# Where eight small shared-expert units stand relative to a loop over sixteen routed experts

**Profiler page.** One profiled execution on the slowest core, in us unless ns is written; L12 is line 12 of the kernel. 1 busy time (PEld: TensorE's weight loads), 2 busy tenths in 40 slices (PEclk: granted clock), 3 DMA queues, 4 the chain that ended last, 5 costly groups with the idle time before them and its releaser, 6 DMA issues.

```text
span 403.2 us, 6465 instructions
## 1 busy us (share of the span) xinstructions
PE 338.2 (84%) x1912; PEld 229.7 (57%) x1912; DVE 264.8 (66%) x700; ACT 163.2 (40%) x271; POOL 118.2 (29%) x216
## 2 busy tenths in 40 slices
PE   3976989989896768899899989979944669999990
PEld 3444868878785644566566556657623325665550
DVE  4051599969978797777697778776267633544447
ACT  1555234361311012576656667657760402222101
POOL 3227439560207314111202120002003740232313
PEclk9995999999999695799999999999975668999996
DMA  5800000027993441123312221159750222232037
GB/s 171 325 0 2 1 0 2 0 111 320 190 208 81 99 98 33 28 61 72 77 37 67 59 62 36 26 189 408 138 207 29 108 86 67 74 94 78 28 95 248
DMA packets 25349, 40.47 MB, mean 100 GB/s; under 512 B 5197, under 2 KB 20376, under 8 KB 24686
## 3 DMA queue, kind: packets, MB, share of 16 engines
q1 hardware_dynamic: 23790, 36.51, 31.5%
q0 software_dynamic: 1536, 3.68, 2.5%
HBM read 18.54 MB, written 9.70 MB: 70 GB/s over the span
## 4 chain that ended last, share of the span: by engine, by line
PE 62%; DVE 22%; issue 4%; ACT 4%; POOL 3%; DMA 2%; SPq 1%; POOLq 0%; DVEq 0%; ACTq 0%
PE psum L1276 10%; PE psum L1210 9%; PE psum L1303 8%; PE psum L1430 7%; PE psum L1290 7%; DVE mx L831 4%; PE psum L1447 3%; PE psum L1259 3%; PE psum L1221 3%; PE psum L1446 3%; PE psum L1148 2%; PE psum L1314 2%; PE psum L1412 1%; DVE bn L695 1%; DMA lngb<-in_lngb 1%
## 5 line engine op out<-in xcount | busy, mean ns | idle before, releaser
L831 DVE TENSOR_REDUCE mx<-psum 128x2 f32<-128x512 f32 x128 | 85.9, 688 | 23.5 <-PE psum L1276 22.7
L1276 PE MATMUL psum<-bands,qT 128*128 128x512 f32 x128 | 62.1, 510 | 9.8 <-DVE mx L831 7.4
L581 ACT ACTIVATE ex<-psum 128x1024 f32<-128x1024 f32 x64 | 62.2, 1025 | 11.5 <-PE psum L1290 10.5
L1276 PEld LDWEIGHTS psum<-bands,qT 128*128 128x128 f32 x128 | 25.3, 204 | 37.4 <-DVE mx L831 29.1
L1290 PE MATMUL psum<-qT,bands 128*128 (+1 forms) x256 | 40.2, 292 | 1.6 <-ACT ex L581 0.8
L1303 PE MATMUL psum<-ex,vstat 128*32 128x256 f32 x512 | 38.6, 389 | 2.0 <-ACT pvT L590 2.0
L1290 PEld LDWEIGHTS psum<-qT,bands 128*128 128x128 f32 x256 | 35.7, 193 | 4.7 <-issue 1.9
L1210 PE MATMUL psum<-xnT,wg 128*128 128x256 f32 x128 | 32.6, 400 | 2.7 <-ACT xnT L477 2.7
L1221 PE MATMUL psum<-wd,hs 128*128 128x256 f32 x128 | 31.7, 395 | 0.6 <-DVE x L805 0.6
L1210 PE MATMUL psum<-xnT,wu 128*128 128x256 f32 x128 | 31.1, 387 | 0.0
L1210 PEld LDWEIGHTS psum<-xnT,wg 128*128 128x128 f32 x128 | 24.9, 199 | 7.2 <-ACT xnT L477 3.8
(11 more groups left out here) (181 smaller groups left out, 587.7 us busy)
## 6 DMA issues: line engine op xcount, KB each, us to landing
bands<-kT SPq DMA_DIRECT2D x128, 64.0 KB, 2.0
wx<-in_wx SPq DMA_DIRECT2D x1, 6240.0 KB, 21.8
kT<-kT SPq DMA_DIRECT2D x16, 256.0 KB, 5.0
xbuf<-bands SPq DMA_DIRECT2D x1, 2176.0 KB, 6.6
etok<-xbuf SPq DMA_DIRECT2D x16, 136.0 KB, 2.1
ypair<-bands SPq DMA_DIRECT2D x1, 2048.0 KB, 13.0
yg<-ypair SPq DMA_DIRECT2D x8, 256.0 KB, 4.5
wx<-in_wx SPq DMA_DIRECT2D x1, 1920.0 KB, 7.7
```

The lines of the kernel that those rows point to most:

```text
L581: nc.scalar.activation(ex[:, 2 * (kv % 2) + tc, :, :], psum[:, 2 + 2 * tc:4 + 2 * tc, :].rearrange("p k (g t) -> p (k g) t", g=2), ACT.Exp ...
L831: V.tensor_reduce(mx[:, sc, hd:hd + 2], bank[i % 2].rearrange("p (g t) -> p g t", g=2), AX.X, ALU.max).then_inc(s["max_done"], 1)
L1276: M.matmul(bank[i % 2], qT1[:, kv, sc * P:sc * P + P], bands1[:, kv, 2 * half:2 * half + 2, :], start=True, stop=True).then_inc(s["t1_mm"], 1)
```

**Old kernel.**

| what | value |
|---|---|
| median of three runs | 405.25 us |
| time of the profiled execution (its span) | 403.2 us |
| PE busy | 338.2 us (84%) |
| DVE busy | 264.8 us (66%) |
| the mixture's share, from the first gate product near 312 us | about 91 us |
| last indirect store of a routed result, issued | 386.75 us |
| first load of `yg` issued | 389.25 us |
| last shared result added to `x` | 393.49 us |
| first weighted sum on DVE (L1127) starts | 393.89 us |
| granted TensorE clock in the slice 340 to 390 us | 1.00 |

**Computes.**

```python
    e = idx.reshape(-1)                       # 2 experts for each token
    buf = zeros((E, CAP, D)).at[e, posc].add(x_pairs)
    g = einsum('ecd,eid->eci', buf, W1); u = einsum('ecd,eid->eci', buf, W3)
    h = silu(g) * u
    out = einsum('eci,edi->ecd', h, W2)
    y_pairs = out[e, posc] * (w.reshape(-1) * valid)[:, None]
    y = y_pairs.reshape(T, K, D).sum(axis=1)
    shared = (silu(xt @ Ws1.T) * (xt @ Ws3.T)) @ Ws2.T
    return y + shared
x = x + tanh(g_ffn[1]) * (the above)(layernorm(x))
```

**Modification.**

`NS`, the number of shared units that stand ahead of the expert loop, goes from 4 to 8. The order is now units 0 to 7 (shared), 8 to 23 (routed experts). `plan` gets the stages of four more shared units at its end, behind everything it held; token loads, bank parity and the unit's own code are the same.

```diff
-NS = 4
+NS = 8
@@ plan
                 ("turn", 1), ("hidden", 2), ("out", 1), ("gate", 3), ("turn", 2), ("hidden", 3)]
-        assert NS == 4
+        for n in range(3, NS - 1):
+            plan += [("gate", n + 1), ("turn", n), ("hidden", n + 1), ("out", n - 1)]
+        assert NS == NC
```

**After the run.** Run time went up by 1.1%.

| | before | after |
|---|---|---|
| median, 12 runs each | 405.12 us | 410.02 us |
| ratio to before | | 1.0107 (95%: 1.0080 to 1.0134) |
| span of the profiled execution | 403.2 us | 408.1 us |
| start of unit 3's gate product (the last one whose place is the same in both) | 327.20 us | 328.42 us |
| from there to the start of the last eviction | 66.3 us | 62.3 us |

The kernel became slower by 1.07%, 4.3 us (3.2 to 5.4); the medians alone lie 4.9 us apart. The table says how: counted from unit 3's gate product, the products are finished 4.0 us sooner, and what follows them takes 7.6 us longer. The last 1.2 us between the two spans lie ahead of unit 3's gate product, in code that the change leaves alone.

A forecast was written before the change was run, and what follows sets the result against it. It took TensorE as the bound from the first routed token to the last product: last eviction 3.9 us earlier at 389.6, plus 17.7, less 1, a span of 406.3 us. Predicted median 408.4 us, range 404.8 to 413.0 us.

The forecast's parts named there:

- The products are bound by TensorE and only change places: From first routed token to the end of the products: TensorE runs back to back, product count unchanged, only order moves.
- The added units fill a wait of 2.2 us: At the front, before the first token rows: four more shared units need no tokens and return 2.2 us.
- The clock stays at full speed, worth 1.7 us: At the front, behind the token wait: TensorE kept busy avoids the fall to 0.50 and 0.65, returning 1.7 us.
- 17.7 us now stand behind the last product, less 1 us that the sums start earlier: At the end: store, landing, loads, sums and output all follow the last product, 17.7 us; earlier sums give back 1 us.
- three shared additions over the store and the loads: At the end of the kernel before: three shared additions and most of the routed store and load ran under each other.
- A sum of +3.1 us, no change by the bound of 1%: Whole kernel: span 406.3 us, 3.1 us over before; median 408.4 us, slower by 0.8%, within the 1% bound.
- the likeliest class: Whole kernel: a change within 1%, chance 0.58, against 0.36 for slower and 0.06 for faster by over 1%.
- The strongest way to a clear loss, the added units at half speed: At the front: 5.3 us per unit instead of 2.66; two make 413.7 us, four 419; slower by over 1%: chance 0.36.

**Why the prediction was right in sign and place, and short in one term.**

The main cause: with all eight shared units ahead of the routed experts and none behind them, the chain that starts at the last routed result (its store, the landing, eight loads, weighted sums, output) has no work of TensorE over it. The time from the last eviction to the end went from 9.7 us to 17.3 us. In the traces 7.0 of these 7.6 us lie between the last eviction and the first weighted sum (0.4 us before, 7.4 after, with VectorE (DVE) idle for 6.98 us until the first loads had landed), and 0.6 us behind it, where VectorE waited for later loads. With the loads filled from the input and freed from the stores, that end took 10.1 us in the changed kernel in place of 17.3 and 8.2 us in the kernel before in place of 9.7, and the new order was the faster one (402.69 us against 404.73). Against the 7.6 us stand 4.0 us won at the front, and the kernel is 4.3 us slower (3.2 to 5.4).

Point by point. The front is counted from the gate product of shared unit 3, which starts at 327.20 us in the kernel before and is the last product whose place the change leaves alone.

- **The products are bound by TensorE and only change places.** Right. Between that gate product and the last eviction nothing but the wait for the first token rows and the clock changed: 66.3 us before, 62.3 us after.
- **The added units fill a wait of 2.2 us.** Right. When they were held back until the first token rows had landed, a wait of 2.1 us came back, that stretch grew from 62.3 to 64.5 us, and the kernel took 1.020 to 1.022 times the time before, in place of 1.011.
- **The clock stays at full speed, worth 1.7 us.** Right in the changed kernel, and the size was right too: with useless products put into the wait of the kernel before, that stretch was 1.8 us shorter, 1.6 us of it by the clock, and the kernel took 0.9937 of its time. It is less sure as a rule: with the units held back the wait was nearly as long, and the clock stayed at 1.00 behind it in both profiles. In the old order with the loads freed from the stores it stood at 0.50 before, in and behind the wait, and so didn't fall there. What makes the clock low behind one such wait and not behind another is open. The Trainium skill, "TensorE: Matmul & The Clock Gate", section "What's actually happening", says that the throttled state is the default, that activity releases it, and that the point of the transition shifts from run to run. The rows agree with two levels and with a point that shifts: in the same code the clock first rose in 330 to 332 us in the kernel before and in 336 to 338 us in the old order with the loads freed. No run here isolates what sets it.
- **17.7 us now stand behind the last product, less 1 us that the sums start earlier.** The first half right, the second mis-sized: this is the term that missed. Measured were 17.3 us in the changed kernel, and 17.5 and 17.3 in the two profiles with units held back, so 0.2 to 0.4 us came back. The sums did begin sooner after the first load was issued (3.6 us in place of 4.6), but VectorE then waited three more times for later loads (0.46, 0.40 and 0.22 us) and came out only 0.4 us ahead. The start of a row of operations was taken for its end; the loads also set the pace of those behind. The working also spoke of three shared additions over the store and the loads; the trace has four behind the last routed eviction (388.15, 390.81, 392.24 and 393.49 us), which changes nothing in the sum.
- **A sum of +3.1 us, no change by the bound of 1%.** The traces give 7.63 - 3.95 = +3.7 us from unit 3's gate product on. The measured +1.07% lies just above the bound and its interval (0.80 to 1.34) on both sides of it, so the likeliest class was missed narrowly, while the time, 410.02 us, is in the range. With 0.3 us for the start of the sums the same calculation gives +3.8 us, 0.9%.
- **The strongest way to a clear loss, the added units at half speed.** It didn't come: they ran at 1.00 from 332 us on.

With six units ahead and two behind, the stretch at the front was as short as with eight (62.3 us), and the kernel took 1.0036 times the time before (1.0007 to 1.0066): the gain is all there with two units moved, and the price is paid by how few are left at the end.

**What to carry to other kernels.**

Independent work is worth most where an engine waits, and this kernel has two such places: 2.2 us for the first tokens, and 7.4 us from the last routed eviction to the first weighted sum. Moving all of it to one place wins the small wait and opens the large one; count, for each place, how much of the wait one unit (2.66 us) covers, and move no more than the wait can take. By that count one added unit would do here; it was not run, and with two added units the kernel was already 0.36% slower than with none (0.07 to 0.66). When a last result is followed by a store and a load of it, price what has run over that chain before taking it away, and price the operations behind it one load at a time.

**What the hardware showed beyond that.**

- Useless products made the kernel faster: 1.9 us of them in a wait of 2.2 us gave 0.9937 (0.9910 to 0.9964), as the granted clock stayed at 1.00 (2.4 GHz) where it had stood at 0.50 (1.2 GHz) and 0.65 in two stretches of 2 us.
- A low clock isn't a fixed price of a wait. After idle times of 2.07 and 2.11 us in front of shared units the clock held, twice; after 2.21 us in front of routed units it fell; and around a wait of 2.23 us, again in front of routed units, it stood at 0.50 from before the wait until behind it.
- DVE's sums of two SBUF operands took 476 to 485 ns with GpSimd at rest, and up to 939 ns beside GpSimd's additions, twelve of them 7.57 us in place of 5.58. The Trainium skill, "SBUF — State Buffer", section "SBUF: two separate sides", says that a DVE operation with two SBUF inputs and a GpSimd one that reads SBUF take a shared pair of ports in turn, each for a whole instruction. The trace agrees that both become slower, as GpSimd's additions went from a median of 726 ns to 812 as well; in what order they took turns no row shows. With the loads freed from the stores, the twelve sums took 2.0 us longer in the new order for it. With the stores' chain in place the overlap is there in both orders (up to 943 ns for a sum before, 833 after).
